# A graph layer's column sums on TensorE: ten split blocks for eleven in the first column group, with a new order of the preparation of h

## The edit

Group 0 has 10 split blocks and 6 whole ones, GpSimd's share of its degrees is two blocks for three, and both whole banks hold equally many blocks, so that one copy and one reciprocal take the place of two. Chunk 0's h is normalised, rounded and split in two halves of three tiles, each with its own semaphore. The first half of chunk 3's squares stands one tile later in ScalarE's program, and in VectorE's program the place of two consecutive degree additions moves from tile 13 and 14 to tile 16 and 17. TensorE's whole blocks wait for the landing of their tile in the whole of group 0, not in the first 22 tiles alone, and GpSimd's additions in group 0 wait for lo_ready throughout.

```diff
-    SPLIT = (11, 12, 12, 12)
+    SPLIT = (10, 12, 12, 12)
-    PER_BANK = tuple((-(-w // 2), w // 2) for w in WHOLE)
+    PER_BANK = tuple(w // WHOLE_BANKS for w in WHOLE)
-    POOL_BLOCKS = (3, 4, 4, 4)
+    POOL_BLOCKS = (2, 4, 4, 4)
...
             def add_degrees(g, i, k):        # GpSimd
-                if g == 0 and (i is None or isinstance(i, int)):
+                if g == 0:
                     pool.wait_ge(lo_ready, unit(g, i, k) + 1)
                 else:
                     pool.wait_ge(adj_landed[slot(g, i, k, RAW)], 16 * uses(g, i, k))
                     wait_back(pool, deg_added, g, i, k, 1)
-                    if g == 0 and k == RAW - 1:
-
-                        wait_chunk(pool, h_ready, i + 1)
...
+            def round_first(places):
+
+                t0 = chunk_tiles(0)[0]
+                return nc.scalar.activation(h_rounded[:, places, :],
+                                            h_all[:, t0 + places.start:t0 + places.stop, 0:D], ACT.Copy)
...
                 for k in range(RAW):         # ScalarE, iteration_0
                     round_adj(0, 0, k)
                     if k == 0:
+                        act.wait_ge(first_h_ready, 1)
+                    if k == RAW // 2:
                         wait_chunk(act, h_ready, 0)
                     fix_h(0, 0, k)
                     if k == 1:
+                        normalise(0, RAW // 2, RAW)
+                        wait_chunk(act, relu_ready, 0)
+                        round_first(slice(RAW // 2, RAW)).then_inc(rounded_ready, 1)
...
-                    if k == 4:               # iteration_1
+                    if k == 5:
                         sum_squares(3, 0, RAW // 2)
...
             act.wait_ge(shift_ready, 1)
-            normalise(0)
-            act.wait_ge(relu_ready, 2)
-            round_h(0)
+            normalise(0, 0, RAW // 2).then_inc(first_relu_ready, 1)
+            act.wait_ge(first_relu_ready, 1)
+            round_first(slice(0, RAW // 2)).then_inc(first_rounded_ready, 1)
...
             split_adj(0, None, 3)            # VectorE
+            dve.wait_ge(first_rounded_ready, 1)
+            first_chunk_lo(slice(0, RAW // 2)).then_inc(first_h_ready, 1)
             dve.wait_ge(x_landed[2], 16)
             chunk_stats(1)
-            chunk_h_lo(0)
             split_adj(0, 0, 0)
             dve.wait_ge(stats_ready, 2)
             chunk_moments()
             head_scale(1)
+            split_adj(0, 0, 1)
             add_degrees(0, None, 2)
-            split_adj(0, 0, 1)
             add_degrees(0, None, 3)
+            wait_chunk(dve, rounded_ready, 0)
+            first_chunk_lo(slice(RAW // 2, RAW)).then_inc(h_ready, 1)
...
             add_degrees(0, 1, 3)
+            split_adj(0, 2, 0)
             add_degrees(0, 1, 4)
-            split_adj(0, 2, 0)
+            split_adj(0, 2, 1)
             add_degrees(0, 1, 5)
-            split_adj(0, 2, 1)
+            split_adj(0, 2, 2)
             add_degrees(0, 2, 0)
-            split_adj(0, 2, 2)
             add_degrees(0, 2, 1)
...
+                elif g == 0 and isinstance(i, int) and i == 0:   # TensorE
+                    if k == 0:
+                        pe.wait_ge(first_relu_ready, 1)
+                    if k == RAW // 2:
+                        wait_chunk(pe, relu_ready, 0)
                 elif g == 0 and k == 0:
                     wait_chunk(pe, relu_ready, i)
-                if g == 0 and (i is None or isinstance(i, int) and i < 3):
+                if g == 0:
 
                     pe.wait_ge(adj_landed[slot(g, i, k, RAW)], 16 * uses(g, i, k))
                     multiply_whole(g, i, k, first, last)
```

More of the change, by code:

```diff
@@ L51, in build_gnn_kernel @@
     assert all(-(-s // PER_ROUND) == ROUNDS for s in SPLIT) and SPLIT_BANK0 + ROUNDS == WHOLE_BANK0
-    assert all(n[0] * SUM_W <= BANK for n in PER_BANK)
+    assert all(n * WHOLE_BANKS == w and n * SUM_W <= BANK for n, w in zip(PER_BANK, WHOLE))
     assert all((s - n) * P <= 2 * BANK for s, n in zip(SPLIT, POOL_BLOCKS))
@@ L98, in build_gnn_kernel @@
         split_sums = sb("split_sums", [P, MAX_COLS])
-        whole_sums = sb("whole_sums", [P, WHOLE_BANKS, max(n[0] for n in PER_BANK) * SUM_W])
+        whole_sums = sb("whole_sums", [P, WHOLE_BANKS, max(PER_BANK) * SUM_W])
         identity = sb("identity", [P, P])
@@ L143, in build_gnn_kernel @@
         head_rstd_ready = sem("head_rstd_ready")
+        first_relu_ready = sem("first_relu_ready")
+        first_rounded_ready = sem("first_rounded_ready")
+        first_h_ready = sem("first_h_ready")
         head_relu_ready = sem("head_relu_ready")
@@ L202, in wait_fixed, with whole_bank_sums @@
                 eng.wait_ge(fixed_ready, unit(g, i, k) + 1 - HALF)
-        def whole_bank_sums(g, b):
-            return sums[:, WHOLE_BANK0 + b, 0:PER_BANK[g][b] * SUM_W]
+        def whole_bank_sums(g):
+            return sums[:, WHOLE_BANK0:WHOLE_BANK0 + WHOLE_BANKS, 0:PER_BANK[g] * SUM_W]
         def degree_sums(g):
@@ L346, in _ @@
                 add_degrees(0, 0, k)
[L347 to L351, removed]
+            with pool.Fori(1, ITERS - 1) as i:
                 for k in range(RAW):
@@ L397, in normalise @@
                     last.then_inc(relu_ready, 1)
+                return last
+            def round_first(places):
+                t0 = chunk_tiles(0)[0]
+                return nc.scalar.activation(h_rounded[:, places, :],
+                                            h_all[:, t0 + places.start:t0 + places.stop, 0:D], ACT.Copy)
             def round_h(i):
@@ L425, in copy_whole @@
                     act.wait_ge(whole_finished, g)
[L426 to L434, removed]
+                nc.scalar.activation(whole_sums[:, :, 0:PER_BANK[g] * SUM_W], whole_bank_sums(g),
+                                     ACT.Copy).then_inc(whole_copied, 1)
             def copy_split(g):
@@ L663, in chunk_h_lo, with first_chunk_lo @@
                                         h_rounded[:, 0:n, :].bitcast(F32), ALU.subtract).then_inc(h_ready, 1)
+            def first_chunk_lo(places):
+                t0 = chunk_tiles(0)[0]
+                rows = slice(t0 + places.start, t0 + places.stop)
+                return nc.vector.tensor_tensor(h_all[:, rows, SUM_W:SUM_W + D], h_all[:, rows, 0:D],
+                                               h_rounded[:, places, :].bitcast(F32), ALU.subtract)
             def second_half_lo():
@@ L702, in step, with inverse @@
                 dve.wait_ge(inv_step, steps[0])
-            def inverse(reciprocals, b0, blocks):
+            def inverse(reciprocals, b0, banks, per_bank):
                 def used(values):
-                    return values[:, b0:b0 + blocks]
+                    return values[:, b0:b0 + banks * per_bank].rearrange("p (b j) -> p b j", j=per_bank)
                 reciprocals(used(inv_deg))
@@ L723, in finish_whole @@
             def finish_whole(g, bank_sums):
-                whole = [bank_sums(b).rearrange("p (j w) -> p j w", w=SUM_W) for b in range(WHOLE_BANKS)]
-                n0 = PER_BANK[g][0]
+                whole = bank_sums.rearrange("p b (j w) -> p b j w", w=SUM_W)
                 def reciprocals(to):
-                    nc.vector.reciprocal(to[:, 0:n0], whole[0][:, :, D])
-                    step(nc.vector.reciprocal(to[:, n0:], whole[1][:, :, D]))
-                inverse(reciprocals, SPLIT[g], WHOLE[g])
+                    step(nc.vector.reciprocal(to, whole[:, :, :, D]))
+                inverse(reciprocals, SPLIT[g], WHOLE_BANKS, PER_BANK[g])
                 for j in range(WHOLE[g]):
-                    last = finish_block(g, SPLIT[g] + j, whole[j // n0][:, j % n0, 0:D])
+                    last = finish_block(g, SPLIT[g] + j, whole[:, j // PER_BANK[g], j % PER_BANK[g], 0:D])
                 last.then_inc(whole_finished, 1)
@@ L742, in reciprocals @@
                         dve.wait_ge(last_degrees_read, 1)
-                    step(nc.vector.reciprocal(to, deg_sums[:, 0:SPLIT[g]]))
-                inverse(reciprocals, 0, SPLIT[g])
+                    step(nc.vector.reciprocal(to, deg_sums[:, 0:SPLIT[g]].rearrange("p (b j) -> p b j",
+                                                                                    b=1)))
+                inverse(reciprocals, 0, 1, SPLIT[g])
             def finish_round(g, r):
@@ L761, in finish_during @@
                 if t == 2:
-                    dve.wait_ge(whole_copied, WHOLE_BANKS * (g + 1))
-                    finish_whole(g, lambda b: whole_sums[:, b, 0:PER_BANK[g][b] * SUM_W])
+                    dve.wait_ge(whole_copied, g + 1)
+                    finish_whole(g, whole_sums[:, :, 0:PER_BANK[g] * SUM_W])
                 if t == 11:
@@ L874, in _ @@
             dve.wait_ge(whole_final, GROUPS)
-            finish_whole(g, lambda b: whole_bank_sums(g, b))
+            finish_whole(g, whole_bank_sums(g))
             dve.wait_ge(degrees_turned, ROUNDS * GROUPS)
@@ L895, in multiply_whole @@
```

(9 more changed lines are left out.)

## The program it belongs to

```python
def ref(x, adj):                       # x: 8192 x 128, adj: 8192 x 8192, f32
    h = relu((x - mean(x)) / sqrt(var(x) + 1e-5))     # by row
    msg = adj.T @ h
    inv_deg = 1.0 / adj.sum(axis=0)
    inv_deg = where(isinf(inv_deg), 0.0, inv_deg)
    return x + msg * inv_deg[:, None]
```

## Baseline

| what | value |
|---|---|
| median of 3 runs | 789.7 us (789.56 to 789.86) |
| the profiled execution, time | 789.97 us |
| the profiled execution, span | 788.0 us |
| TensorE busy | 779.8 us, 99% |
| VectorE busy | 770.2 us, 98% |
| ScalarE busy | 532.8 us, 68% |
| GpSimd busy | 620.8 us, 79% |
| DMA, mean over the span | 352 GB/s |
| chain of waits, by engine | PE 80%, DVE 7%, issue 4%, ACT 4%, DMA 4% |

### Profiler output for the unedited kernel

How to read it: one execution, slowest core, us unless ns; L and a number is a source line. 1 busy time by engine, 2 the same in 40 slices (tenths; PEclk the granted TensorE clock), 3 DMA queues, 4 the chain that set the end, 5 groups by cost and what they waited for, 6 DMA issues and landing times.

```text
span 788.0 us, 14448 instructions
## 1 busy us (share of the span) xinstructions
PE 779.8 (99%) x4602; PEld 687.4 (87%) x4602; DVE 770.2 (98%) x673; ACT 532.8 (68%) x886; POOL 620.8 (79%) x285
## 2 busy tenths in 40 slices
PE   9999999999999999999999999999999999999998
PEld 7888999999988888888888888888888888888886
DVE  8989999999999999999999999999999999999997
ACT  5898999986765656656676555665667665665664
POOL 5446788784486789999959669999995768999994
PEclk9999999999999999999999999999999999999999
DMA  9999999999999999999999999999999999999991
GB/s 356 393 382 360 421 386 345 349 348 353 346 332 353 346 371 394 357 359 351 358 347 338 338 333 415 363 363 352 353 360 335 343 341 350 403 368 358 350 352 54
DMA packets 53587, 277.29 MB, mean 352 GB/s; under 512 B 4400, under 2 KB 20784, under 8 KB 20784
## 3 DMA queue, kind: packets, MB, share of 16 engines
q1 hardware_dynamic: 53552, 276.84, 95.4%
HBM read 272.63 MB, written 4.19 MB: 351 GB/s over the span
## 4 chain that ended last, share of the span: by engine, by line
PE 80%; DVE 7%; issue 4%; ACT 4%; DMA 4%; SPq 0%; DVEq 0%; ACTq 0%
PE sums L925 54%; PE sums L902 25%; DMA adj_raw<-in_adj_dram 4%; DVE sums L695 4%; DVE adj_lo L677 2%; ACT adj_hi L409 2%; ACT h_all L382 1%; DVE x_sb L719 1%; ACT h_all L394 1%; PE sums L1020 1%; PE sums L967 1%; ACT h_fixed L414 0%; PE sums L982 0%; ACT h_rounded L401 0%; DVE inv_clamped L710 0%
## 5 line engine op out<-in xcount | busy, mean ns | idle before, releaser
L315 POOL TENSOR_TENSOR deg_pool<-deg_pool,adj_raw 128x512 f32<-128x512 f32 (+1 forms) x252 | 588.1, 2334 | 142.1 <-DVE sums L695 69.5
L409 ACT ACTIVATE adj_hi<-adj_raw 128x1536 fp32r<-128x1536 f32 (+1 forms) x256 | 373.6, 1459 | 240.7 <-PE sums L925 220.3
L677 DVE TENSOR_TENSOR adj_lo<-adj_raw,adj_hi 128x1536 fp32r<-128x1536 f32 (+1 forms) x256 | 448.8, 1753 | 8.6 <-ACT adj_hi L409 6.1
L925 PE MATMUL sums<-adj_hi,h_fixed 128*128 128x512 f32 x1524 | 406.8, 401 | 1.3 <-ACT h_fixed L414 1.2
L925 PEld LDWEIGHTS sums<-adj_hi,h_fixed 128*128 128x128 f32 x1524 | 267.0, 189 | 43.0 <-ACT adj_hi L409 1.9
L695 DVE TENSOR_TENSOR sums<-adj_raw,sums 128x1024 f32<-128x1024 f32 x248 | 301.8, 1217 | 0.1
L902 PEld LDWEIGHTS sums<-h_all,adj_raw 128*128 128x128 f32 x2176 | 280.8, 191 | 18.5 <-issue 0.6
L902 PE MATMUL sums<-h_all,adj_raw 128*128 (+1 forms) x2176 | 283.9, 275 | 0.2 <-ACT adj_hi L409 0.2
L925 PE MATMUL sums<-adj_lo,h_fixed 128*128 128x512 f32 x762 | 213.7, 387 | 1.6 <-DVE adj_lo L677 1.2
L925 PEld LDWEIGHTS sums<-adj_lo,h_fixed 128*128 128x128 f32 x762 | 141.4, 188 | 32.4 <-DVE adj_lo L677 4.5
L414 ACT ACTIVATE h_fixed<-h_all 128x256 fp32r (+1 forms) x254 | 102.0, 401 | 0.2 <-DVE h_all L661 0.2
(11 more groups left out here) (57 smaller groups left out, 108.9 us busy)
## 6 DMA issues: line engine op xcount, KB each, us to landing
adj_raw<-in_adj_dram SPq DMA_DIRECT2D x256, 1024.0 KB, 5.7
out_dram<-x_sb SPq DMA_DIRECT2D x3, 1024.0 KB, 8.7
x_sb<-in_x_dram SPq DMA_DIRECT2D x6, 384.0 KB, 7.4
x_sb<-in_x_dram SPq DMA_DIRECT2D x2, 768.0 KB, 9.8
out_dram<-x_sb SPq DMA_DIRECT2D x6, 128.0 KB, 1.9
x_sb<-in_x_dram SPq DMA_DIRECT2D x1, 256.0 KB, 2.8
out_dram<-x_sb SPq DMA_DIRECT2D x1, 256.0 KB, 2.3
```

The source lines that it names most:

```text
L315: nc.gpsimd.tensor_tensor(part, part, adj_cols, ALU.add).then_inc(pool_added, 1)
L409: nc.scalar.activation(adj_hi[:, s, 0:split_cols(g)], adj_raw[:, slot(g, i, k, RAW), 0:split_cols(g)], ACT.Copy).then_inc(hi_ready, 1)
L677: nc.vector.tensor_tensor(adj_lo[:, s, 0:cols], adj_raw[:, raw, 0:cols], adj_hi[:, s, 0:cols].bitcast(F32), ALU.subtract).then_inc(lo_read ...
L925: mm = nc.tensor.matmul(sums[:, SPLIT_BANK0 + b, 0:w], weights, moving[:, s, c:c + w], start=first and p == 0, stop=last and p == 2, skip_ ...
```

## Measured

The kernel needs nearly the same time, 0.12% more.

The changed kernel takes 791.0 us (median of 20 runs, 790.58 to 792.21); the kernel before, on the same chip, takes 789.87 us. The ratio is 1.0012, with a 95% interval of 1.0006 to 1.0017: about 1 us slower. The forecast was 789.3 us, a shade faster than the 789.7 us known then.

A forecast was written before the change was run, and what follows sets the result against it. The prediction took TensorE to bound most tiles of group 0. Its terms summed as 789.7 + 2.4 (dearer blocks) - 2.7 (stalls, halves) = 789.4 us; it gave 789.3 us as likeliest, between 787.0 and 791.8 us.

The forecast's parts named there:

- the price of a block: Group 0, TensorE: moving one block from split to whole adds 0.03 to 0.05 us a tile, 1.8 to 3.1 us over 64 tiles.
- TensorE sets the pace of group 0: Group 0: TensorE is the limit for most tiles; a tile costs 3.03 us and nothing waits inside it.
- the 0.21 us for a whole block: Group 0, TensorE: a whole block is two passes, 2 x 0.104 = 0.21 us, from ten passes in 1.04 us.
- the prediction's two figures, 0.16 and 0.18: Group 0, TensorE: a split block's three products take 0.18 us by share of columns, 0.16 us at a column a cycle.
- The cause of the stalls: While h chunks are made, VectorE and ScalarE load stalls TensorE; relief recovers 2 to 3 us of 2.55 us idle, 20-80 us.
- The rival, that latency in the serial chain keeps the stalls: Group 0: stalls hang on normalising, rounding and subtracting in series, and stay: 792 us; no own chance, slower overall 0.26.
- The 0.5 us for chunk 0's h in halves: Group 0, chunk 0: h arriving in halves was expected to save some 0.5 us more.
- The sum itself: Whole kernel: 789.7 + 2.4 for dearer blocks - 2.7 for recovered stalls and halves = 789.4 us, about no change.

## Review

### Why the prediction was off by the price of a block and by the halves

The kernel became slower by 0.12% (interval 0.06 to 0.17%), about 1 us. Moving one block of group 0 from split to whole, with the lighter tiles that it leaves, came out near nothing: it costs TensorE 0.059 us in each of 64 tiles, 3.8 us, and recovers 3.4 us of stalls. What made the kernel slower is chunk 0's h in halves: with the whole change but the halves it took 789.6 us beside 790.13 for the kernel before, a ratio of 0.9998 (0.9989 to 1.0007, which just touches the interval of the whole change), and the traces with and without them differ by 0.9 us.

- That TensorE sets the pace of group 0 was right. Its step from tile to tile went from 3.0285 to 3.0877 us, although VectorE and ScalarE had less to do; and with one whole block multiplied twice, which loads no other engine, the step grew by 0.236 us and the kernel took 803.84 us (one run).
- The price of a block was the mis-sized term. The prediction put 1.8 to 3.1 us on the 64 tiles and used 2.4 us; it measured 64 x 0.0592 = 3.8 us. The step that failed is the 0.21 us for a whole block, read as two tenths of the stretch from the first of ten whole passes to the first split product. The ends of that stretch belong to overlapping matmuls, so an average over it is not what one more block adds. Averaged over 39 tiles, 8 passes take 0.808 us (group 1), 10 passes 1.033 (group 0 before), 12 passes 1.257 (after) and 14 passes 1.480 us (one block multiplied twice): each block adds 0.22 us, 0.224 in this change. The split block taken away gives back 0.165 us (1.831 us for 1.996), near the lower of the prediction's two figures, 0.16 and 0.18. The net price is the difference of these two, so 0.016 us too little on the whole block alone makes 1.0 us in 64 tiles.
- The trace before already held two lengths of that stretch, in group 1 and group 0, and the difference was there to be read, 0.225 us. A tile of group 1, with 12 split and 4 whole blocks, has a step of 2.95 us and a tile of group 0, with 11 and 5, one of 3.03 us; the 0.08 us for one block moved, 5.1 us in 64 tiles, would have been too much, as the split block gives back only 0.146 us there. In the kernel before, TensorE, in group 1 (start us, us):

```profile
300.66 1.05 PE L902 MATMUL sums<-h_all,adj_raw 128*128 x8
301.47 1.62 PE L925 MATMUL sums<-adj_hi,h_fixed 128*128 128x512 f32 x6
302.93 0.84 PE L925 MATMUL sums<-adj_lo,h_fixed 128*128 128x512 f32 x3
303.61 1.05 PE L902 MATMUL sums<-h_all,adj_raw 128*128 x8
```

- The cause of the stalls was judged rightly: 2 to 3 us were expected back from the load on VectorE and ScalarE, out of 2.55 us of visible gaps between 20 and 80 us. By the starts of tiles group 0 loses more than the gaps show, 5.67 us beyond the steady step, and the block counts alone brought this to 2.29 us, 3.4 us less: 2.4 us of it in tiles 4 to 22, from 20 to 82 us, and 0.9 us in tiles 0 and 1, where the prediction did not count any. The rival, that latency in the serial chain keeps the stalls, did not come about.
- The 0.5 us for chunk 0's h in halves had the wrong sign. Without the halves the whole change's loss beyond the steady step is 1.43 us, with them 2.32 us; with the halves and the block counts only the kernel took 792.61 us, a ratio of 1.0037 (1.0023 to 1.0051) to the kernel before, where the block counts alone gave 0.9996 (0.9986 to 1.0006). Two early tiles gain 0.36 us from the halves, as was hoped. But the tile just before the second half takes 4.3 to 4.6 us for 3.1 to 3.2 us without them (both with 10 split blocks): the second half's normalising, rounding and remainder stand in the two engines' programs ahead of this tile's own adj_hi and adj_lo, and the later adj_lo ran into GpSimd's additions and took 2.02 us for 1.49.
- That the rest of the new order does something was not in the sum. With the order but the old block counts the loss is 4.50 us for 5.67, and the time does not leave its interval (0.9995, 0.9981 to 1.0010); in the kernel without the halves the loss falls to 1.43 us. This is one trace of each, and times that overlap: that it gains is likely, its size open. The kernel with 11 split blocks and the order without the halves was not tried, nor were the waits on landing in all of group 0 and GpSimd's waits on lo_ready by themselves; the steady step is 3.0877 us with and without them.
- The other terms: group 0 starts 0.81 us later in the trace after, and this is hardly the change's doing. The first tile stands behind 28 products with the identity that open TensorE's program and are the same in every kernel here:

```profile
1.57 5.01 PE L1047 MATMUL sums<-identity 128*128 128x128 f32 x28 [1.57 <-POOL identity L331]
1.58 5.94 PE L1063 MATMUL sums<-identity 128*128 128x128 f32 x28 [1.58 <-POOL identity L330]
```

They start 0.213 us apart at first and 0.112 us apart later. The granted clock's first record, 1.00, begins where they change, at 5.00 us in the trace before and 6.94 us in the one after; in the seven traces between 4.60 and 7.23 us, with the first tile between 6.54 and 7.49 us. With 0.81 us taken off, the two traces differ by 0.1 us only, so the size of the slowdown rests on the times of 20 runs each and on the runs without the halves, not on this pair of traces. From group 1's start to the end the change saves 0.40 us, of which the two tiles of group 1 that handle group 0's third round of split blocks, now two for three, give 0.11 and 0.12 us.
- The sum itself: 2 to 3 us and 0.5 us are 2.5 to 3.5 us, of which it used 2.7. That the time still lay within 0.2% and in the range is in part luck: the price of the block and the halves each came out 1.4 us dearer than in the sum, and larger recovered stalls, the rest of the order and the later groups gave back about 2.5 us.

### What to carry to other kernels

When the engine that sets the pace has a steady step, price a unit of work by the difference between two lengths of the same stretch that differ by that unit, for instance in two groups of the same kernel: here that gave 0.225 us for a whole block, and 0.224 us came. A stretch's length divided by its parts gave 0.208 us. Where the unit is moved and its two prices nearly cancel, as 0.224 and 0.165 us do here, such an error decides the sign, and both prices need a range. Moving work from a busy engine to the one that is the limit pays only for the tiles that stall: here 64 tiles paid 0.059 us each, and before the change seven lost 0.6 to 0.9 us each. Splitting a preparation step into halves to start sooner puts the second half in front of other work in in-order programs; look at which tile's operands then come late.

### What the runs showed of the hardware

VectorE's subtraction and GpSimd's additions lengthen each other, and the one that starts second seems to pay. In tile 6 of the kernel after, adj_lo started while GpSimd's additions had 0.67 us to run (28.66 to 29.33 us), and took 2.02 us for 1.49. In the kernel before, both orders stand side by side (start us, us):

```profile
138.48 1.62 DVE L677 TENSOR_TENSOR adj_lo<-adj_raw,adj_hi 128x1408 fp32r<-128x1408 f32 x1
138.65 2.31 POOL L315 TENSOR_TENSOR deg_pool<-deg_pool,adj_raw 128x384 f32<-128x384 f32 x1 [0.34 <-DVE sums L695]
...
141.32 1.02 POOL L315 TENSOR_TENSOR deg_pool<-deg_pool,adj_raw 128x384 f32<-128x384 f32 x1 [0.35 <-DVE sums L695]
...
142.06 1.76 DVE L677 TENSOR_TENSOR adj_lo<-adj_raw,adj_hi 128x1408 fp32r<-128x1408 f32 x1 [0.82 <-ACT adj_hi L409]
```

GpSimd's addition takes 2.31 us where it starts behind adj_lo and 1.02 us where it starts ahead; adj_lo takes 1.62 and 1.76 us. With 10 split blocks, adj_lo takes 1.582 us on average between 100 and 180 us where only the block counts were changed, and 1.489 us in the kernel after, where GpSimd's additions wait for it. The Trainium skill, in "GPSIMD Engine Reference", section "8. Key points", says that GpSimd shares its SBUF interfaces with VectorE and contends with VectorE instructions that read two SBUF inputs; these rows agree. No run here took GpSimd's additions away.

The step of this TensorE-bound stretch is very regular: 3.0877 us over 39 tiles in four kernels with different preparation of h, equal to the last digit shown.

At the start, the moment from which the granted clock is on record as 1.00 (2.4 GHz) lay anywhere between 4.60 and 7.23 us in seven traces, while TensorE ran the same 28 products from 1.57 us on; these took 4.82 to 6.07 us. Between two single traces that alone can make a difference as large as the effect of this change.
